# Bias products, front norm and last body reordered; low parts of the later weight pieces on GpSimd

**Profile.** The page is one execution under the profiler, slowest core; times in us unless marked ns, Lnnn a source line. Parts: engine busy times, 40 slices in busy tenths (PEclk is TensorE's granted clock), DMA queues, the critical chain, the costliest instruction groups (busy, mean ns, idle before and its releaser), DMA issues.

```text
span 584.7 us, 13866 instructions
## 1 busy us (share of the span) xinstructions
PE 533.7 (91%) x5500; PEld 490.2 (84%) x5500; DVE 324.3 (55%) x813; ACT 291.7 (50%) x700; POOL 220.6 (38%) x238
## 2 busy tenths in 40 slices
PE   8767778879999999999999999999999999989895
PEld 6667667778889989999989988998999988989785
DVE  3544654456545765375546764476546654646363
ACT  2235444435654555455554656355545555455322
POOL 4133333323452444444453345343444345325211
PEclk9979979989999999999999999999999999989799
DMA  8545112010001100020002000110001000100000
...
DMA packets 15217, 21.12 MB, mean 36 GB/s; under 512 B 2432, under 2 KB 11538, under 8 KB 15122
## 3 DMA queue, kind: packets, MB, share of 16 engines
...
...
## 4 chain that ended last, share of the span: by engine, by line
PE 63%; DVE 10%; POOL 10%; ACT 7%; issue 5%; SPq 3%; DMA 2%; ACTq 0%; DVEq 0%; POOLq 0%
PE psD L424 14%; PE psD L426 11%; PE psD L425 11%; PE psC L555 5%; PE psS L533 5%; PE psT L543 4%; PE psD L441 3%; PE psD L465 3%; POOL prob L1225 3%; POOL sT_lo L1182 3%; DVE sm L1145 2%; ACT PT L796 1%; POOL prob L1238 1%; PE psD L507 1%; DMA btok_rows<-btok 1%
## 5 line engine op out<-in xcount | busy, mean ns | idle before, releaser
L1238 POOL TENSOR_TENSOR prob<-prob,rc 69x552 f32<-69x552 f32 x64 | 70.8, 1106 | 186.9 <-DVE rc L1147 169.4
L424 PE MATMUL psD<-XT_hi,Wqkv_hi 128*128 128x276 f32 x384 | 126.2, 329 | 8.6 <-DVE tokx L837 3.3
L1225 POOL TENSOR_TENSOR prob<-prob,mx 69x552 f32<-69x552 f32 x64 | 72.5, 1132 | 118.8 <-DVE mx L1120 118.8
L426 PE MATMUL psD<-XT_hi,Wqkv_lo 128*128 128x276 f32 x384 | 113.6, 296 | 0.0
L425 PE MATMUL psD<-XT_lo,Wqkv_hi 128*128 128x276 f32 x384 | 113.5, 296 | 0.0
L424 PEld LDWEIGHTS psD<-XT_hi,Wqkv_hi 128*128 128x128 f32 x384 | 74.5, 194 | 15.6 <-DVE tokx L837 3.4
L425 PEld LDWEIGHTS psD<-XT_lo,Wqkv_hi 128*128 128x128 f32 x384 | 74.6, 194 | 0.0
L426 PEld LDWEIGHTS psD<-XT_hi,Wqkv_lo 128*128 128x128 f32 x384 | 74.3, 193 | 0.0
L1115 DVE TENSOR_TENSOR prob<-psS,bias 69x552 f32<-69x552 f32 x64 | 46.2, 722 | 49.9 <-PE psS L533 41.9
L712 ACT ACTIVATE prob<-prob 69x552 f32<-69x552 f32 x64 | 42.6, 666 | 39.9 <-POOL prob L1225 39.4
L1145 DVE TENSOR_REDUCE sm<-prob 69x8 f32<-69x552 f32 x64 | 45.9, 717 | 15.1 <-ACT prob L712 15.1
...
## 6 DMA issues: line engine op xcount, KB each, us to landing
...
```

Source lines behind the costliest of these rows:

```text
L424: pe.matmul(out_ap, w[0], x[0], start=first, stop=False)
L426: return pe.matmul(out_ap, w[1], x[0], start=False, stop=last)
L1225: pool.tensor_tensor(pr[:], pr[:], mx[m % 2][:].unsqueeze(2).to_broadcast((S, 2 * GB, S)), ALU.subtract).then_inc(shifted, 1)
L1238: pool.tensor_tensor(pr[:], pr[:], rc[m % 2][:].unsqueeze(2).to_broadcast((S, 2 * GB, S)), ALU.mult).then_inc(probs_ready, 1)
```

**Old kernel.**

| what | before |
|---|---|
| median of 3 runs | 587.77 us (587.35 to 588.27) |
| the profiled execution | 586.41 us, span 584.7 us |
| busy: TensorE / VectorE / ScalarE / GpSimd | 533.7 / 324.3 / 291.7 / 220.6 us |
| chain that ended last, by engine | PE 63%, DVE 10%, POOL 10%, ACT 7%, issue 5%, SP queue 3%, DMA 2% |
| DMA | 21.12 MB, 36 GB/s over the span |

**Reference program.**

```python
h = tok_ref(x, W, b, cls_token, pos_embedding, gamma, beta)      # patches @ W + b, + pos, layernorm
h = jnp.concatenate([h, txt], axis=1)                            # (32, 69, 256)
h = h + attn(layernorm(h), Wq, Wk, Wv, Wo, rel_bias_table)
#   scores = q @ k * scale + position_bias;  probs = softmax(scores);  (probs @ v) @ Wo
#   position_bias[h, i, j] = rel_bias_table[bucket(j - i), h]
h = h + ffn(layernorm(h), gate_w, Wu, Wv, Wo)
#   w = softmax(top2(x @ gate_w));  out = sum_e w_e * ((silu(x @ Wu_e) * (x @ Wv_e)) @ Wo_e)
```

**Patch.**

1. **Bias.** `onehot` now has 128 rows, four shifted copies of the 32 buckets, and `table_sb` is a block-diagonal matrix of four copies of the table, written by four small loads into a cleared tile. 18 products give the bias of four keys each, for all heads, in the banks of scores and context; three ScalarE copies scale it into `bias`. `skewed`, `RT8` and their loads go.
2. **Start.** `btok` is a third row of the product with ones and copied by ScalarE. The token products begin with the second half of `Wtok`. The `keep_clock` counts change from 22, 8 and 36 to 10, 6 and 32, in another bank. SP's list has another order, and piece 1 waits for two ScalarE copies, as its buffer now holds the mask of `select`.
3. **Gate mix.** `select` and `wT` have 128 rows, of which those behind the 16th hold zeros, cleared once in the start.
4. **Pieces.** Piece i is split in slot i - 5, counted from slot 0 of body 0. ScalarE casts it ahead of the slot's Q and K copies; VectorE makes the low parts of 3, 4 and 5 behind the reciprocal, GpSimd those of 6 to 16 behind its product.
5. **Front norm.** Statistics ahead of the row sum of slot 3, the power ahead of GpSimd's product.
6. **Gate and rounding.** Top-two weights at the end of slot 4 instead of in slot 5, their low part and rounding earlier in slot 5; in slot 7 the last two roundings between the Q and K copies and the exponential.
7. **Last body.** The back norm's rows stand behind the softmax steps of slot 2, their transposes open slot 3; in slot 6 the gate products stand together behind the last transposes of probabilities.

The core of the diff:

```diff
+    if b == LAST and n == 2:
+        second = v
+    if b == LAST and n == 3:
+        first = [("xb", k, 0), ("xb", k, 1)] + first
+    if b == LAST and n == 6:
+        first, second = [], v + [("wT", k, 0)] + [("mix", k, i) for i in range(FT)]
...
-        select = sb("select", [2 * E, FT, P], F32R)
+        select = sb("select", [P, FT, P], F32R)
...
-        wT = sb("wT", [2 * E, COLS], F32R)
+        wT = sb("wT", [P, COLS], F32R)
...
-        later = {**{(0, n): [6 + n] for n in range(SLOTS)}, (1, 0): [14], (1, 1): [15], (1, 2): [16]}
-        hi_at = {(-1, 5): [3], (-1, 6): [4], (-1, 7): [5], **later}
-        lo_at = {(-1, 6): [3], (-1, 7): [4], (0, 0): [5, 6], **{k: v for k, v in later.items() if k != (0, 0)}}
-        skew_heads = (slice(0, 4), slice(4, HEADS))
+        split_at = {divmod(i - 5, SLOTS): i for i in range(3, len(pieces))}
...
+            load_piece(0)
+            sp.wait_ge(table_cleared, 1)
+            for i in range(KEYS):
+                sp.dma_start(table_sb[BUCKETS * i:BUCKETS * i + BUCKETS, HEADS * i:HEADS * i + HEADS], table)\
+                  .then_inc(table_consts, 16)
+            sp.wait_ge(select_ready, 1)
+            sp.wait_ge(wT_cleared, 1)
+            load_piece(1)
+            load_piece(2)
...
-            load_bias(0)
...
-            keep_clock(22, psS[:, 1, :])
+            keep_clock(10)
             pe.wait_ge(ones_ready, 1)
-            pe.wait_ge(affine_consts, 32)
-            pe.matmul(psT[:, 0, :], ones[:], affine_row[:].rearrange("o a e -> o (a e)"), start=True, stop=True)\
-              .then_inc(affine_done, 1)
+            pe.wait_ge(affine_consts, 16 * 3)
+            pe.matmul(psS[:, 0, :], ones[:], affine_row[:, 0:2, :].rearrange("o a e -> o (a e)"), start=True, stop=True)
+            pe.matmul(psS[:, 1, 0:D], ones[:], affine_row[:, 2, :], start=True, stop=True).then_inc(affine_done, 1)
+            keep_clock(6)
             dense("tok", 0, 0)
-            pe.wait_ge(table_consts, 16 * 2)
-            pe.matmul(psC[0:HEADS, 0, 0:NREL], table_sb, onehot_sb, start=True, stop=True).then_inc(rel_done, 1)
             dense("tok", 1, 0)
-            keep_clock(8, psS[:, 1, :])
+            pe.wait_ge(table_consts, 16 * (1 + KEYS))
+            pe.wait_ge(affine_ready, 1)
+            pe.wait_ge(btok_ready, 1)
+            for c in range(-(-S // KEYS)):
+                at = KEYS * HEADS * (c % 8)
+                mm = pe.matmul(bias_bank[c // 8][0:S, at:at + KEYS * HEADS], onehot_sb[:, S - 1 - KEYS * c:2 * S - 1 - KEYS * c],
+                               table_sb, start=True, stop=True)
+            mm.then_inc(bias_done, 1)
             pe.wait_ge(clsn_ready, 1)
             for k in range(KD):
-                mm = pe.transpose(psS[:, 0, BATCH * k:BATCH * k + BATCH], clsn32[:, P * k:P * k + P], ident[0:BATCH, 0:BATCH])
+                mm = pe.transpose(psT[:, 0, BATCH * k:BATCH * k + BATCH], clsn32[:, P * k:P * k + P], ident[0:BATCH, 0:BATCH])
             mm.then_inc(clsT_done, 1)
-            keep_clock(36, psS[:, 1, :])
+            keep_clock(32)
...
+            act.dma_start(Wtok[:, 0:3, :], wtok[:, 0:3, :]).then_inc(wtok_loaded[0], 16)
+            act.dma_start(cls32, cls[0].partition_broadcast(BATCH)).then_inc(cls_consts, 16)
+            act.dma_start(pos32, pos[0].partition_broadcast(BATCH)).then_inc(cls_consts, 16)
             act.wait_ge(masks_made, 4)
             act.copy(select[:], select_f).then_inc(select_ready, 1)
             act.wait_ge(affine_done, 1)
-            act.copy(affine[:].rearrange("p a e -> p (a e)"), psT[:, 0, :]).then_inc(affine_ready, 1)
+            act.copy(affine[:].rearrange("p a e -> p (a e)"), psS[:, 0, :]).then_inc(affine_ready, 1)
+            act.copy(btok_rows[:], psS[:, 1, 0:D]).then_inc(btok_ready, 1)
+            act.copy(wT[:, 0:D], zeros)
+            act.copy(wT[:, D:COLS], zeros[:, 0:COLS - D]).then_inc(wT_cleared, 1)
             piece(0)
+            act.wait_ge(bias_done, 1)
+            for i in range(3):
+                lo, hi = 32 * i, min(32 * i + 32, S)
+                last = act.activation(bias[:, :, lo:hi], bias_bank[i][0:S, 0:HEADS * (hi - lo)].rearrange("p (k h) -> p h k", h=HEADS),
+                                      ACT.Copy, scale=1 / SCALE)
+            last.then_inc(bias_ready, 1)
             act.wait_ge(clsT_done, 1)
...
+                    if back and n == 2 and b < LAST:
                         rows_back(b - 1, (0, 1)).then_inc(ln_out["back"], 1)
                     if front and n == 4:
                         rows_front(b + 1, b + 2)
                     if alive(m):
                         act.wait_ge(ctx_done, m + 1)
                         act.copy(ctxT[0][:, m % PAIRS, :], psC[:, 0, 0:COLS]).then_inc(ctx_hi, 1)
+                    if (b, n) in split_at:
+                        piece(split_at[b, n])
+                    if back and n == 5:
+                        gate_high_part(b - 1)
                     waiting = alive(m + 2)
+                    if back and n == 7 and not first:
+                        high_part(b - 1, 2)
+                        high_part(b - 1, 3)
                     for j in first:
                         dense(*j)
+                        if back and n == 7:
+                            high_part(b - 1, 2 if j[0] == "q" else 3)
                         if waiting and (j[0] == "k" or (j[0], j[2]) == ("xf", 1)):
                             exp(m + 2)
                             waiting = False
                     if waiting:
                         exp(m + 2)
-                    if back and n == 7:
-                        high_part(b - 1, 2)
-                        high_part(b - 1, 3)
+                    if back and n == 2 and b == LAST:
+                        rows_back(b - 1, (0, 1)).then_inc(ln_out["back"], 1)
                     if alive(m + 1):
                         act.wait_ge(probsT_done, m + 2)
...
                         lo_part(ctxT[1][:, m % PAIRS, :], psC[:, 0, 0:COLS], ctxT[0][:, m % PAIRS, :]).then_inc(ctx_lo, 1)
+                    if back and n == 2 and b == LAST:
+                        shift_of("back", b - 1)
+                        rows_back(b - 1, 2).then_inc(ln_out["back"], 1)
+                    if back and n == 5:
+                        top2_low_part(b - 1)
+                    if front and n == 3:
+                        front_stats(b + 1, (tile,))
                     if front and n == 2:
...
-                        top2_weights(b - 1)
                     for j in before_sum[len(first):]:
                         dense(*j)
-                    for i in lo_at.get((b, n), ()):
-                        piece(i)
                     if alive(m + 2):
                         dve.wait_ge(exp_done, m + 3)
                         dve.tensor_reduce(sm[m % 2][:], prob[m % 2][:], AX.X, ALU.add).then_inc(sum_ready, 1)
@@ -1147,14 +1162,15 @@
                         dve.reciprocal(rc[m % 2][:], sm[m % 2][:]).then_inc(recip_ready, 1)
                     if back and n == 1:
                         back_stats(b - 1)
-                    if front and n == 3:
-                        front_stats(b + 1, (tile,))
                     for j in behind_sum:
                         dense(*j)
                     if back and n == 3:
                         top2_earlier(b - 1)
-                    if back and n == 5:
-                        top2_low_part(b - 1)
+                    if back and n == 4:
+                        top2_keep(b - 1)
+                        top2_weights(b - 1)
+                    if (b, n) in split_at and split_at[b, n] <= STAGES + 2:
+                        piece(split_at[b, n])
                     if (b, n) == (0, 7):
                         dve.wait_ge(gate_hi, 1)
...
+                    if front and n == 3:
+                        power("front", b + 1)
                     if front and n == 2:
                         tok_power(b + 2)
                     if back and n == 4:
@@ -1237,10 +1256,14 @@
                         pool.wait_ge(recip_ready, m + 3)
                         pool.tensor_tensor(pr[:], pr[:], rc[m % 2][:].unsqueeze(2).to_broadcast((S, 2 * GB, S)),
                                            ALU.mult).then_inc(probs_ready, 1)
+                    if (b, n) in split_at and split_at[b, n] > STAGES + 2:
+                        i = split_at[b, n]
+                        pool.wait_ge(piece_hi, i + 1)
+                        if i == STAGES + 3:
+                            pool.wait_ge(piece_split, i)
+                        pool.tensor_tensor(pieces[i][2], staged(i), pieces[i][1].bitcast(F32), ALU.subtract).then_inc(piece_split, 1)
                     if back and n == 1:
                         power("back", b - 1)
-                    if front and n == 3:
-                        power("front", b + 1)
                     if back and n == 3:
                         gating(b - 1, 0)
...
```

152 lines of the change are left out of this document (64 added, 88 removed).

**After the run.** Run time went down by 7.8%.

The changed kernel takes 543.6 us (541.44 to 543.98, four runs) against 588.02 for the kernel before beside it (587.35 to 591.71): a ratio of 0.9225, interval 0.918 to 0.927. The profiled execution took 541.44, its span is 539.7 for 584.7, so 45.0 us are to be placed. Of the four executions the profiled one is the fastest, at a mean clock of 0.992; the other three took 2.1 to 2.5 us more at 0.986.

| stretch | before | after | gain | forecast |
|---|---|---|---|---|
| start to the first sum | 33.25 | 30.50 | 2.75 | 7.5 |
| to body 0 | 11.11 | 10.34 | 0.8 | 0.3 |
| body 0 | 62.20 | 48.99 | 13.2 | 12.6 |
| body 1 | 70.11 | 59.41 | 10.7 | 7.1 |
| bodies 2 to 6 | 319.7 | 305.2 | 14.5 | 8.0 |

A forecast was written before the change was run, and what follows sets the result against it. TensorE was taken to bound the middle bodies, waits the start and body 0. Gains 7.5 + 0.3 + 12.6 + 7.1 + 8.0 + 3.5 = 39.0 off 584.7, plus 1.7 and 1.4, gave 549 us; range 541 to 556 (0.60), 8 in 10 538 to 563.

The forecast's parts named there:

- the token sum can go about 1 us earlier: Start: with btok through TensorE, the token sum at 11.12 no longer waits for GpSimd's and moves about 1 us earlier.
- a first sum after 28: Start: sign that the prediction is wrong; the first sum of bias and scores was expected near 25.7.
- The GpSimd loop of 6.1: Body 0: GpSimd's softmax loop of 3.98 us plus a low part of 2.1 sets a slot of 6.1, against 7.11.
- VectorE's 0.96 a slot: Body 0, lower bound: slots lose only VectorE's low part of 0.96 us each, a gain of 6.
- The front norm was priced at 1.3: Statistics and power ahead of the row sum are covered by VectorE's wait; uncovered they cost some 1.3 us once a body.
- The padding's 0.6: Middle bodies: gate products over 128 rows instead of 16 save 0.28 us twice a body, so 0.6; between 0 and 0.8.
- The norm's term: Middle bodies: the 0.9 us wait on `act_f` between the up-products closes, with a tenth elsewhere: 1.0 a body.
- the halt goes: Last body: TensorE's 1.63 us halt on the norm's rows goes as they and their transposes move a slot later.
- the loop through TensorE: Rival, chance 0.18: body 0 keeps its 1.65 us halt on the probabilities, gains 6, body 1 about 5; 558 us.
- The one without a gain in the gate products: Rival, chance 0.11: the 0.22 spacing doesn't depend on the rows, so the gate products gain nothing; 553.5 us.
- GpSimd as a bound that decides: Rival, chance 0.03: GpSimd's low parts in bodies 0 and 1 make the change slower, from 5.6 us each.
- More than forecast: Rival, chance 0.07: TensorE sets all slots, body 0 takes 45, every middle body loses 2; 541 us, down to 536.

The follow-up runs named there:

- a1_clock: The changed kernel with 22 instead of 10 idle transposes ahead of the product of gamma, beta and btok at the start: 540.37 us, ratio 0.9196.
- b2_ahead: The changed kernel with the low parts of pieces 6 to 16 on VectorE ahead of the row sum, ScalarE still casting early: 539.0 us, ratio 0.9146.
- d1_cast: The kernel before, with ScalarE casting the weight piece right behind its copy of the context in bodies 0 and 1: 565.56 us, ratio 0.9605.
- a3_norm: The changed kernel with the front norm's statistics behind the row sum again and GpSimd's power behind its product: 558.2 us, ratio 0.9487.
- e1_gate: The changed kernel with the low part of the gate weights, once in body 0's last slot, on GpSimd instead of VectorE: 541.67 us, ratio 0.9198.
- a2_narrow: The changed kernel with the gate products over 16 rows again instead of 128: 547.49 us, ratio 0.9306.
- b1_cast: The changed kernel with ScalarE's last two casts of the mixed rows behind the exponential again in a body's last slot: 548.02 us, ratio 0.9308.
- a5_last: The changed kernel with the last body in the order of the other bodies again (norm's rows, transposes and gate products): 542.61 us, ratio 0.9211.

**Why the prediction was right in its sum, and where its steps failed.**

The time, 543.6 for 549, lies inside the range because two errors of about 5 and 10 us point in opposite ways.

- **Start, 7.5 forecast, 2.75 measured: failed.** The bias wait went as said, and ScalarE's three copies hid. The step that failed is "the token sum can go about 1 us earlier": it came at 13.69 and not near 10.1. The change also cut the idle transposes ahead of it from 22 to 10, which had no term in the sum; TensorE then worked at half its rate to 12.6, and the clock fell again at 26. `a1_clock` gives 3.1 of the missing 4.8 back. The rest is that even there the token sum stands at 11.80, 1.7 later than forecast, since it waits for token products that begin at 9.01, for 7.60 before. The text's own bound, a first sum after 28, was passed.
- **Body 0, 12.6 forecast, 13.2 measured: the sum met by luck, its parts not.** The GpSimd loop of 6.1 was met in two of its four slots (6.13, 6.10; the others took 4.28 and 5.52), and the last slot took 7.93 where 5.4 was forecast. The step that failed is what bounds a slot. The prediction read the wait of 3.57 us on ScalarE's late cast in the earlier trace rows (2.05 of it lies behind the end of the exponential), but its floor was VectorE's 0.96 a slot and its sum GpSimd's new queue. The low part was free on VectorE (`b2_ahead`, `d1_cast`), the early cast alone gives 11.0 in body 0 and 7.4 in body 1, and GpSimd's low parts are a loss of 3. The front norm was priced at 1.3; its late place costs 5.1 by `a3_norm` and 5.3 by `d1_cast` against `b2_ahead`, with an estimated 3.4 us of full clock that the price left out.
- **Body 1, 7.1 forecast, 10.7 measured: under-sized.** It followed the middle body, whose gain was too small by 1.4, and it came out 1.6 us below one, where 0.6 above was forecast. `e1_gate` shows that 2.5 us pass from one body to the other at the same total, so the two are better read together: 23.9 for 19.7. The granted clock rose from 0.95 to 1.00 in both, an estimated 6.6 us of full clock.
- **Bodies 2 to 6, 1.6 a body forecast, 2.9 measured: under-sized.** The padding's 0.6 is 0.68 by `a2_narrow`. The norm's term, the 0.9 of one wait and a tenth, is 1.53 by `a3_norm`: the wait's row leaves out a second halt in the same body, 0.22 on ScalarE's Q copy, and a halt costs more than its idle time (in `b1_cast` the product behind the halt of 0.44 starts 0.73 after the one ahead, where 0.13 is usual). ScalarE's casts between Q and K, 1.02 by `b1_cast`, had no term at all; TensorE's wait on `sT_lo`, which they close, was 1.1 us in five times before.
- **Last body and tail, 3.5 forecast, 3.0 measured: the size met by luck.** The step that failed is that the halt goes: it moved. With the order undone (`a5_last`) the stretch still takes 86.03, 2.3 us less than before, so at most 0.7 is the reorder's by these single executions. And the 3.0 hold only where the clock doesn't fall in slot 3: with the fall the changed order takes 88.3, as before. What gives the 2.3 stays open.

Of the rivals, the loop through TensorE falls, as TensorE waits for the probabilities once in the whole kernel, 0.5 us. The one without a gain in the gate products falls by `a2_narrow`. GpSimd as a bound that decides falls by its size: low parts of 1.84 against the 5.6 needed. Its idea, the two engines holding each other up, is seen in single steps; what it costs by itself isn't priced, only GpSimd's low parts as a whole, 3 us. "More than forecast" had a middle body lose 2; it lost 3.05, but body 0 didn't come to its 45.
